# First router and dispatch inside the first cross-attention, shift blend on TensorE, second cross-attention begun in the shift's last steps

## What was changed

- The router and the shared expert of layer 0 move into the loop of the first cross-attention, which grows from 19 to 26 steps. Each step turns and multiplies one block's row; VectorE's choice is cut into eight parts, two a step, for a group of four blocks. GpSimd writes the normalised rows, sends blocks 0 to 4 in steps 14 to 18, and the others behind the loop. The shared expert runs transposed, four blocks at once, in steps 19 to 25. PSUM bank 3 leaves the ring of score banks (seven to six) and holds transposed maxima, rows, logits and ranks. Sigmoids of the first three groups are made from Exp.
- In the shift the unshifted part is a product with a diagonal matrix, added in PSUM; the f_xs and f_part operations go. GpSimd adds the four expert rows in pairs, and VectorE adds two sums instead of four rows.
- The first four steps of the second cross-attention are issued among the last four of the shift (n = 17 to 20).

```diff
-        RING0 = (4, 5, 6, 7, 1, 2, 3)
-        RING1 = (7, 0, 1, 2, 5, 6)
+        RING0 = (4, 5, 6, 7, 1, 2)
+        RING1 = (1, 0, 5, 2, 7, 6)
...
-            for t in range(NB + 3):
+            for t in range(NB + 10):
                 if t < NB:
                     scores(t, 0)
+                if ranked_at(t):
+                    rank_rows0(pe, t, (t - RG - 9) // RG)
                 if 2 <= t < NB + 2:
                     scores_T(t, 0)
-                if t >= 3:
+                if 3 <= t < NB + 3:
                     pe.wait_ge(S["vT_ready"], 2 * (t - 2))
                     pe.wait_ge(S["e_ready"], HX * (t - 3) + 4)
                     if t == 3:
                         pe.wait_ge(x_ready, done)
                     await_count(pe, S["att_ready"], t - 3)
                     weigh(pe, t - 3, 0, 0, 0)
+                if 6 <= t < NB + 6:
+                    turn_rows0(pe, t, t - 6)
                 if t < NB:
                     scores(t, 1)
-                if t >= 3:
+                if 3 <= t < NB + 3:
                     weigh(pe, t - 3, 0, 1, 0)
+                if t == NB + 3:
+                    gate_up0(pe, 0)
+                if 6 <= t < NB + 6:
+                    route_logits0(pe, t - 6)
                 if 2 <= t < NB + 2:
                     scores_T(t, 1)
-                if t >= 3:
+                if 3 <= t < NB + 3:
                     pe.wait_ge(S["e_ready"], HX * (t - 3) + 8)
                     weigh(pe, t - 3, 1, 0, 0)
                     weigh(pe, t - 3, 1, 1, 0).then_inc(S["pv_done"], 1)
                 if t < NB:
                     maxima(t)
+                if t in (NB + 5, NB + 7, NB + 9):
+                    down0(pe, (t - NB - 5) // 2, done + NB)
+                if NB + 3 <= t < NB + 10:
+                    gate_up0(pe, t - NB - 2)
+            down0(pe, 3, done + NB)
...
+                    exps(act, t - 2, t - 2, [ring0(t, 4 + j) for j in range(4)], 0, DX ** -0.5)
+                if t == NB + 3:
+                    nc.scalar.preload_act_table(ACT.Sigmoid)
+                    first_of_last(act)
+                if 6 <= t < NB + 6:
+                    keep_hT0(act, t - 6)
+                if t in (NB + 3, NB + 4):
+                    sigmoid0(act, t - NB - 3)
+                if 6 <= t < NB + 6:
+                    keep_scores(act, t - 6)
+                if t >= NB + 5:
+                    sigmoid0(act, t - NB - 3)
+                if 2 <= t < NB + 2:
+                    exps(act, t - 2, t - 2, [ring0(t, 12 + j) for j in range(4)], 1, DX ** -0.5)
+            sigmoid0(act, 7)
...
+                    route0_at(dve, t, par)
+                    if t in HIDDEN0[par]:
+                        hidden0(dve, HIDDEN0[par][t])
+                if t in (NB + 6, NB + 8):
+                    add0(dve, t - NB - 6)
+                    add0(dve, t - NB - 5)
+            hidden0(dve, 7)
+            for q in range(4, 8):
+                add0(dve, q)
...
+                    scaled_row(pool, t - 5, rdone + NB)
+                if RG + 10 <= t < RG + 10 + RG + 1:
+                    send_slots(pool, t - RG - 10)
...
+            for b in range(RG + 1, NB):
+                send_slots(pool, b)
+
+        def scaled_row(pool, b, done):
+
+            pool.wait_ge(rstd_ready, done + b + 1)
+            nc.gpsimd.tensor_scalar(rows[:, b, 0:D], x_sb[:, b, :], moments[:, b, 0:1], rstd[:, b:b + 1],
+                                    ALU.subtract, ALU.mult).then_inc(m_h_ready, 1)
...
+        def turn_rows0(pe, t, r):
+            pe.wait_ge(m_h_ready, r + 1)
+            pe.wait_ge(cross["mx_ready"], min(t, NB))
+            await_count(pe, m_s_ready, r)
+            await_count(pe, r_taken, (t - RG - 5) // RG)
+            for i in range(KT):
+                mm = nc.tensor.transpose(bank[:, 3, i * T:(i + 1) * T], rows[:, r, i * 128:(i + 1) * 128], ident)
+            mm.then_inc(m_hT_in_psum, 1)
+
+        def route_logits0(pe, r):
+            if r == 0:
+                pe.wait_ge(m_w_loaded, 16 * 4)
+            pe.wait_ge(m_hT_ready, r + 1)
+            for i in range(KT):
+                mm = nc.tensor.matmul(bank[:, 3, D:D + EX0], l_hT[:, i, r, :], m_wr[:, i, :],
+                                      start=(i == 0), stop=(i == KT - 1))
+            mm.then_inc(m_logit_in_psum, 1)
...
+        def ranked_at(t):
+
+            return t >= RG + 9 and t % RG == 1 and t <= NB + 9
+
+        def rank_rows0(pe, t, g):
+            pe.wait_ge(m_hot_ready, g + 1)
+            pe.wait_ge(cross["mx_ready"], min(t, NB))
+            pe.wait_ge(m_s_ready, min(t - 6, NB))
+            nc.tensor.matmul(m_ranks, table("before"), r_chosen[:, :, :], start=True, stop=False)
+            for b in range(RG - 1):
+                nc.tensor.matmul(m_ranks[:, b + 1:RG, :], ones,
+                                 r_chosen[:, b:b + 1, :].to_broadcast([128, RG - 1 - b, EX0]),
+                                 start=False, stop=False)
+            nc.tensor.matmul(m_ranks, ones, r_seen[:, :].unsqueeze(1).to_broadcast([128, RG, EX0]),
+                             start=False, stop=True).then_inc(m_rank_in_psum, 1)
...
+        def keep_scores(act, r):
+            g = r // RG
+            act.wait_ge(m_logit_in_psum, r + 1)
+            await_count(act, m_hot_ready, g - 1)
+            kept, logit = r_score[:, g % 2, r % RG, :], bank[:, 3, D:D + EX0]
+            if exp_scores(g):
+                nc.scalar.activation(kept, logit, ACT.Exp, scale=-1.0).then_inc(m_s_ready, 1)
+            elif r % RG == 0:
+                nc.scalar.copy(kept, logit).then_inc(m_s_ready, 1)
+            else:
+                nc.scalar.activation(kept, logit, ACT.Sigmoid).then_inc(m_s_ready, 1)
...
+            elif part == 6:
+                dve.wait_ge(m_rank_in_psum, g + 1)
+                tt(r_t[:, :, :, :], r_hot[:, :, :, :], m_ranks.unsqueeze(2).to_broadcast([128, RG, TOP0, EX0]),
+                   ALU.mult).then_inc(r_taken, 1)
+                seq(nc.vector.tensor_reduce(r_all[:, :], r_chosen[:, :, :].rearrange("p b e -> p e b"), AX.X, ALU.add))
+                seq(tt(r_seen[:, :], r_seen[:, :], r_all[:, :], ALU.add))
...
+        def route0_at(dve, t, half):
+
+            g = (t - RG - 6) // RG
+            if t >= RG + 6 and g < NB // RG:
+                route0(dve, g, 2 * ((t - RG - 6) % RG) + half)
+
+        def send_slots(pool, b):
+
+            if b == 0:
+                pool.wait_ge(slots_zero, 16 * 14)
+                pool.wait_ge(back_to_ready, 1)
+            pool.wait_ge(m_slot_ready, b // RG + 1)
+            pool.wait_ge(m_h_ready, b + 1)
+            for k in range(TOP0):
+                pool.indirect_dma_start(
+                    out=xp_dram, out_offset=bass.IndirectOffsetOnAxis(ap=m_slot[:, b, k:k + 1], axis=0),
+                    in_=rows[:, b, :], in_offset=None, bounds_check=SLOTS - 1,
+                    oob_is_err=False).then_inc(rows_sent, 16)
...
+        LEAD = NB + 1
...
-                    await_count(pe, f_xs_ready, n - 2)
+                    await_count(pe, f_z_ready, n - 2)
                     for t in range(KT):
-                        mm = nc.tensor.matmul(bank[:, SHIFTED[p1], 0:D], f_hT[:, p1, t, :], f_wshift[:, t, :],
-                                              start=(t == 0), stop=(t == KT - 1))
+                        nc.tensor.matmul(bank[:, SHIFTED[p1], 0:D], f_hT[:, p1, t, 0:T], f_wshift[:, t, :],
+                                         start=(t == 0), stop=False)
+                    for t in range(KT):
+                        mm = nc.tensor.matmul(bank[:, SHIFTED[p1], t * 128:(t + 1) * 128], f_hT[:, p1, t, T // 2:T + T // 2],
+                                              f_keep[:, t, :], start=False, stop=(t == KT - 1))
...
-                if live(n, 2):
-                    dve.wait_ge(f_shift_in_psum, n - 1)
-                    await_count(dve, f_z_ready, n - 3)
-                    nc.vector.tensor_tensor(f_xs[:, p0, :], bank[:, SHIFTED[p0], 0:D], f_part[:, p0, :],
-                                            ALU.add).then_inc(f_xs_ready, 1)
...
-                    dve.wait_ge(f_xs_ready, n - 1)
+                    dve.wait_ge(f_shift_in_psum, n - 1)
                     hold(dve)
-                    count.did(nc.vector.bn_stats(bn6[:, 2, :], f_xs[:, p0, :]))
+                    count.did(nc.vector.bn_stats(bn6[:, 2, :], bank[:, SHIFTED[p0], 0:D]))
                     count.sync(dve)
+                    await_count(dve, f_z_ready, n - 3)
                     hold(dve)
                     count.did(nc.vector.bn_aggr(f_mom[:, p0, :], bn6[:, 2, :]))
-                if live(n, 1):
-                    dve.wait_ge(f_h_ready, n)
-                    await_count(dve, f_xs_ready, n - 2)
-                    count.did(nc.vector.tensor_tensor(f_part[:, p1, :], f_h[:, p1, :], f_gate[:, 1, :],
-                                                      ALU.mult))
...
-                    dve.wait_ge(y_in[u % GB], 16 * uses(0, GB))
```

(122 more changed lines are left out.)

310 lines of the change are left out of this document (140 added, 170 removed).

## What the kernel has to compute

```python
# layer 0
x = x + attention(ln(x))                      # in each block, 16 heads, 76 of 128 keys
x = x + cross_attention(ln(x), context)       # 16 blocks, 8 heads, softmax
h = ln(x)
scores = sigmoid(h @ router_w.T)              # 32 experts
groups = top_k(sum(top_k(scores + bias by 8 groups, 2)), 3)
topk_idx = top_k(scores in those groups, 4);  w = 2.5 * own scores / their sum
slot = expert * 80 + rank of the row in its expert      # rows past 80 are dropped
x = x + sum over k of w * expert(h) + shared(h)         # each silu(h Wg) * (h Wu) @ Wd
# layer 1
h = ln(x)
x_shift = (roll(h, -64, rows) @ W_shift.T) * g + h * (1 - g)  # g = sigmoid(gate)
k, v = ln(x_shift) @ W_key.T, ... @ W_value.T
wkv = exp(-u * sigmoid(k)) * v;  state_t = state_(t-1) * w + wkv_t;  x = x + states @ W_out
x = x + cross_attention with unit-length q and k, scale 5
x = x + mixture of 8 experts, 2 of each row, and a shared one
```

## Baseline

| | before |
|---|---|
| median of 3 runs | 990.21 us (988.7 to 999.12) |
| the profiled execution's own time | 985.24 us |
| its span in the profile | 983.4 us |
| TensorE busy | 780.2 us (79%) |
| VectorE busy | 617.1 us (63%) |
| ScalarE busy | 386.9 us (39%) |
| GpSimd busy | 360.4 us (37%) |
| mean granted TensorE clock | 0.895 |

### One profiled run, no edit

The page is one execution under the profiler, slowest core; times in us unless marked ns, Lnnn a source line. Parts: engine busy times, 40 slices in busy tenths (PEclk is TensorE's granted clock), DMA queues, the critical chain, the costliest instruction groups (busy, mean ns, idle before and its releaser), DMA issues. The chain is left out here.

```text
span 983.4 us, 20432 instructions
## 1 busy us (share of the span) xinstructions
PE 780.2 (79%) x6873; PEld 503.3 (51%) x6873; DVE 617.1 (63%) x1871; ACT 386.9 (39%) x998; POOL 360.4 (37%) x521
## 2 busy tenths in 40 slices
PE   2799999976978999798821993776789999889990
PEld 1466666664545555455511662444435555547870
DVE  3788888755535656259940675888836566475564
ACT  1344444430534555522200332333358777403440
POOL 4000001103434655305774452233334446562551
PEclk9999999986979999999955996778869999989995
DMA  5970000001455011301001795521011111123437
GB/s 180 435 317 2 2 1 0 1 2 51 153 201 191 24 34 41 113 1 41 10 4 29 226 276 195 182 87 59 1 33 35 41 33 59 51 81 116 149 124 256
DMA packets 69696, 94.32 MB, mean 96 GB/s; under 512 B 10391, under 2 KB 60721, under 8 KB 68448
## 3 DMA queue, kind: packets, MB, share of 16 engines
q1 hardware_dynamic: 61584, 82.10, 24.9%
q0 software_dynamic: 8016, 11.00, 3.3%
HBM read 50.04 MB, written 52.77 MB: 105 GB/s over the span
## 5 line engine op out<-in xcount | busy, mean ns | idle before, releaser
L871 ACT ACTIVATE c_e<-bank 128x512 f32<-128x512 f32 x256 | 132.1, 603 | 94.4 <-PE bank L818 76.8
L480 POOL TENSOR_TENSOR rstd<-moments,minus_half 128x1 f32<-128x1 f32 x80 | 49.8, 623 | 233.7 <-DVE moments L474 233.7
L917 DVE TENSOR_REDUCE c_max<-bank 128x2 f32<-128x512 f32 x128 | 83.1, 683 | 74.6 <-PE bank L793 74.6
L1446 POOL DMA_INDIRECT xp_dram<-both,m_slot x64 | 62.7, 979 | 53.0 <-issue 52.7
L767 PE MATMUL bank<-c_e,c_vT 128*32 128x256 f32 x1024 | 69.4, 389 | 3.6 <-DVE c_att L905 3.4
L767 PE MATMUL bank<-c_e,const 128*32 128x256 f32 x1024 | 67.5, 380 | 0.0
L793 PE MATMUL bank<-c_k,c_qm 32*128 32x256 f32 x512 | 46.8, 456 | 13.4 <-issue 10.2
L2107 POOL DMA_INDIRECT back_dram<-c_e,t_to x39 | 37.9, 972 | 39.6 <-DVE t_to L2061 28.9
L818 PE MATMUL bank<-c_q,c_k 32*128 32x256 f32 x512 | 48.9, 415 | 4.0 <-DVE c_max L917 4.0
L767 PEld LDWEIGHTS bank<-c_e,c_vT 128*32 128x32 f32 x1024 | 27.5, 110 | 40.7 <-issue 30.0
L905 DVE TENSOR_TENSOR c_att<-bank,c_inv 128x256 f32<-128x256 f32 x32 | 13.5, 422 | 52.4 <-ACT c_inv L882 52.4
(11 more groups left out here) (285 smaller groups left out, 1907.7 us busy)
## 6 DMA issues: line engine op xcount, KB each, us to landing
xp_dram<-c_e SPq DMA_DIRECT2D x8, 2048.0 KB, 21.9
both<-back_dram SPq DMA_DIRECT2D x24, 512.0 KB, 4.1
back_dram<-both SPq DMA_DIRECT2D x16, 512.0 KB, 4.6
wgu<-in_W_gu SPq DMA_DIRECT2D x32, 256.0 KB, 3.7
d_x<-xp_dram SPq DMA_DIRECT2D x39, 128.5 KB
c_ctx<-in_context SPq DMA_DIRECT2D x32, 128.0 KB, 2.3
c_vT_in<-in_contextT SPq DMA_DIRECT2D x32, 128.0 KB, 2.2
wdn<-in_W_down SPq DMA_DIRECT2D x32, 128.0 KB, 4.1
```

The lines of the kernel that those rows point to most:

```text
L480: nc.gpsimd.tensor_tensor(rstd[:, bass.ds(b, 1)], moments[:, b, 1:2], minus_half[:, 0:1], ALU.pow).then_inc(ready or rstd_ready, 1)
L871: nc.scalar.activation(c_e[:, b % 2, par, j, :], bank[:, banks[j], :], ACT.Exp, scale=scale).then_inc(cross["e_ready"], 1)
L917: nc.vector.tensor_reduce(c_max[:, t % 2, par, :, at:at + 1], bank[:, ring0(t, 8 * par + j), :].rearrange("p (a m) -> p a m", a=2), AX.X, ...
L1446: pool.indirect_dma_start(out=xp_dram, out_offset=bass.IndirectOffsetOnAxis(ap=m_slot[:, b, k:k + 1], axis=0), in_=rows[:, b, :], in_offse ...
```

## Expected

GpSimd's send queue was taken to bound the first dispatch, VectorE to carry the shift, and half-idle engines to leave room at the joint: 990 - 33 - 18 - 8 = 931 us, forecast 936 us allowing for waits, range 914 to 962.

## Timing with the edit

Faster: a run takes 3.9% less time than it did.

| | before | after |
|---|---|---|
| median | 990.77 us of 4 runs (988.7 to 999.12) | 957.45 us of 4 runs (947.25 to 961.55) |
| ratio, 95% interval | | 0.9614 (0.9513 to 0.9716) |
| the profiled execution's own time | 985.24 us | 947.25 us |
| its span | 983.4 us | 945.4 us |
| VectorE / GpSimd busy | 617.1 / 360.4 us | 598.8 / 406.1 us |

The kernel is faster by 33 us, about 3.4%, by the medians. The ratio takes the fast runs alone and leaves out the one of 961.55 us, so it says 3.9% (2.8 to 4.9%). The forecast was 936 us, a gain of 54 us; the time lies in the range of 914 to 962 us, near its slow edge.

The account below looks back on a forecast made before the run.

Parts of the forecast that it names:

- the experts start earlier: First expert dispatch: 20 of 64 sends go inside the cross-attention, so the experts start 33 us earlier.
- The cost inside the loop: First cross-attention: routing adds 1 us in four steps, 2.5 us in six, 1.5 us in three, some 23 us.
- GpSimd two additions (1.5 us), both with room: Shift: GpSimd has room for two additions, 1.5 us; the step falls by 1.1 us in 16 steps, 18 us.
- Interleaved, I take 8 us from the pair: Shift's last four steps and second cross-attention's start: interleaving them gains 8 us, as engines there are half idle.
- a reserve of 5: Whole kernel: waits between in-order engines usually keep a part, so 931 us became 936 us.
- the rival that was named: Whole kernel: stalls in cross-attention and shift make it slower, about 1004 us; chance of slower 0.04.
- routing chains that stall TensorE by 6 us in 13 steps: First cross-attention: routing chains and six ring banks cost 78 us, turning the first term to a 22 us loss.
- GpSimd's additions holding up the statistics in the shift: Shift: GpSimd's additions delay the statistics and take the shift's gain, forecast as 18 us.

## Afterwards

### Why the prediction was right in sign and range, and too hopeful by 21 us

**Main cause, as forecast: the experts start earlier, because GpSimd's sends start earlier.** The prediction said that the 64 sends at 1.28 us each set the start of the experts, and that 20 of them inside the cross-attention leave 56 us behind it. With the router and dispatch moved alone and everything behind them as before, the kernel took 960.76 us, ratio 0.9636 (0.9570 to 0.9701), against 0.9614 (0.9513 to 0.9716) of the whole change: nearly all of the gain. With all 64 sends put behind the cross-attention's loop the ratio was 0.9803 (0.9759 to 0.9847), 19 us more, the last send started at 522.7 us instead of 499.3, and TensorE's first expert product at 527.5 us instead of 504.3. The pitch of 1.28 us held. The cost inside the loop came out as forecast or a little lower: ten steps that took 100.6 us (294.51 to 395.07) took 115.6 us (295.23 to 410.78) in the profile after and up to 120.7 us in five other kernels with this loop, where 19 us more had been put down for them. The parts of it were less exact. The step before the change was read as about 9.2 us, but the last six are 9.6 us apart (337.32 to 395.07). In the profile after these six are 11.8 us apart, 2.2 us more, and TensorE is busy for 11.4 us of each instead of 9.3. So the growth is about TensorE's own added work, 2.1 us a step where 1.5 us had been put down.

**The size of that term was forecast as 33 us; the run times agree, the traces give 23 to 32 us.** With the router and dispatch moved alone the median was 33.0 us under that of before on the same chip (993.79 us). In the traces the last send started at 531.1 us before, at 499.3 us in the whole change, and at 505.5 to 508.3 us in five other kernels with the same code up to there. Both ends of the 32 us are single traces of unusually short executions: that of before (985.24 us) was faster than every other one (987.52 us at least), and that of the whole change was the fastest of its four. So neither 23 nor 32 us is a firm size. A part of the 6 to 9 us between the whole change and the other five arises before any code that the change touches. In the first attention GpSimd's power stands at 97.18 us in the whole change (97.20 before), and at 99.9 to 100.9 us in four of the five, here without interleaving:

```profile
97.18 0.55 POOL L482 TENSOR_TENSOR rstd<-moments,minus_half 128x1 f32<-128x1 f32 x1 [11.45 <-DVE moments L476]
```

```profile
100.14 0.55 POOL L482 TENSOR_TENSOR rstd<-moments,minus_half 128x1 f32<-128x1 f32 x1 [11.44 <-DVE moments L476]
```

The rest arises in the cross-attention's loop and in the wait for the last group's slots: GpSimd's subtraction for the sixth block starts at 295.23 us in the whole change and at 300.67 us without interleaving, for the last block at 410.78 and 418.41 us. Both timelines, the whole change first:

```profile
295.23 1.25 POOL L1021 TENSOR_TENSOR c_q<-c_qm,c_mx 128x512 f32<-128x512 f32 x1
...
410.78 1.29 POOL L1021 TENSOR_TENSOR c_q<-c_qm,c_mx 128x512 f32<-128x512 f32 x1 [1.02 <-ACT c_mx L905]
```

```profile
300.67 1.26 POOL L1021 TENSOR_TENSOR c_q<-c_qm,c_mx 128x512 f32<-128x512 f32 x1 [0.90 <-ACT c_mx L905]
...
418.41 1.28 POOL L1021 TENSOR_TENSOR c_q<-c_qm,c_mx 128x512 f32<-128x512 f32 x1 [1.00 <-ACT c_mx L905]
```

As the code is the same up to there, this is a difference between executions; its cause wasn't tried.

**The step that failed in the shift: "GpSimd two additions (1.5 us), both with room".** The forecast for the stage that shifts rows by half a block and blends them was a step of 5.3 us instead of 6.4, for 18 us; it measured 5.76 us and 10 us. GpSimd had the room, but not at that place in its order: the pair additions run just when VectorE's moments of the newly summed row (mean and variance) are ready, and the power (variance to the -1/2) that the row's normalisation waits for stands behind them. From the moments' operation to that normalisation went from 0.93 to 1.74 us. With the power moved ahead of the pairs the step was 5.25 us and the kernel took 950.28 us (ratio 0.9566); with the additions left on VectorE it was 5.65 us and 956.96 us (0.9649). So the blend on TensorE gave 0.7 us a step, and the pairs took back the 0.85 us that they saved. A second part of the loss is the two engines side by side: the moments' operation took 0.53 us beside the additions and 0.16 us without them. The Trainium skill says in "SBUF — State Buffer", section "SBUF: two separate sides", that VectorE and GpSimd share one port pair to SBUF, and that when a VectorE instruction with two inputs in SBUF meets a GpSimd one that reads SBUF, the one that started first keeps the pair to its end and the other waits. The trace agrees: the moments' operation, which has two such inputs, started 0.21 us behind GpSimd's additions and took 0.53 us. In "Perfetto Trace Analysis", section "Optimizing Scalar/DVE Operations", it warns that work taken from VectorE to GpSimd may not help for that reason; a step took 5.65 us without that move and 5.76 us with it, and it helped, by 0.4 us, only with the power put first.

**The step that failed at the joint: "Interleaved, I take 8 us from the pair".** The first four steps of the second cross-attention were issued among the last four of the shift, and this was valued by the idle time that the engines had there. That reading was off already: of the 13.6 us from the shift's last normalised row to its end (700.0 to 713.6 us before) VectorE was busy for 11.2 us and TensorE for 8.2; only ScalarE (5.7) and GpSimd (3.5) were half idle or more. The interleaving did bring the second cross-attention's first row 7.7 us closer to the shift's last normalised one (6.9 us instead of 14.6), but the next five rows took 39.1 us instead of 28.6. In all, from the shift's last normalised row to the second cross-attention's sixth one went from 42.2 to 45.9 us, and back to 43.2 us with the interleaving undone. The kernel's ratio hardly moved (0.9615 with it undone, 0.9614 with it). Put on the same queues in one fixed order, a shift product waits behind a product that waits for GpSimd (2.66, 1.00, 2.68 us of idle TensorE in three steps), so waits of the two chains add up. TensorE's clock goes with it: in before the shift's last steps ran at full clock (1.00 from 700 to 712 us) and 714 to 726 us were at half; interleaved, the engine was idle 2.66 us before the first of these products and was then at 0.50, the 1.2 GHz level, for all of 668 to 692 us. In interleaved kernels whose clock was 0.64 or 0.72 in that stretch it took 44.1 and 43.6 us. That points to the clock for the larger part of the loss; it isn't shown apart from the shared order.

In sum: 33 + 18 + 8 was forecast, less a reserve of 5; 32 + 10 - 4 was in the profile. The shift lacks 8 us and the joint 12 us, 20 of the 26 us between the sum of 931 us and the 957 us measured. The other 6 us, and the reserve of 5 us, are smaller than the spread of the new kernel's own executions (947 to 962 us). Of the rival that was named, one half didn't come about, routing chains that stall TensorE by 6 us in 13 steps: a step grew by 1.5 to 2.0 us on average over ten steps. The other half did in part, GpSimd's additions holding up the statistics in the shift: they took back all that moving them had saved.

### What to carry to other kernels

When a chain of fixed-pitch sends sets the start of a stage, count the sends that are left behind the work that hides them. Hiding them gave less than their own time: 20 sends, 26 us, brought the last one forward by 14 to 23 us. Idle shares don't say that work may be moved to an engine: look which result of that engine the bottleneck waits for at that moment, and put the moved work behind it (5.76 against 5.25 us a step for two swapped lines). Two short chains of dependent steps gained nothing here from being interleaved on in-order queues, where a wait of one holds up ready work of the other. Half-filled steps may also lose TensorE's clock (0.50 over 24 us here).

### What the runs showed of the hardware that was not expected

- VectorE's small operations stretched beside GpSimd's two-input additions in SBUF: a 128x2 addition 0.53 us instead of 0.16, and a 128x256 subtract-and-multiply 0.80 us instead of 0.41.
- GpSimd's 128x1 power behind the moments of the blended row took 0.99 us at its median in the new kernel, where it was 0.66 us before and with the row additions left on VectorE. Its cause wasn't tried.
- The normalisation of 128x256 that VectorE read from SBUF in 0.41 us took 0.53 to 0.55 us when it read PSUM, with and without additions beside it; this cost of the blend on TensorE, 0.13 us a step, wasn't in the sum.
- The sends of 128 rows kept their pitch of 1.28 us whether VectorE and TensorE were full beside them or idle (before the change, VectorE 23.18 and TensorE 21.78 us busy of 25 from 450 us on, 4.54 and 2.25 us from 500 us on).
